# Reordering SyncE's queue, the prologue and the tail, and filling three gaps of TensorE with unused matmuls, in a kernel of cross-attention and routed experts

**Trace summary.** How to read it: one execution, slowest core, us unless ns; L and a number is a source line. 1 busy time by engine, 2 the same in 40 slices (tenths; PEclk the granted TensorE clock), 3 DMA queues, 4 the chain that set the end, 5 groups by cost and what they waited for, 6 DMA issues and landing times. The chain is left out here.

```text
span 1204.9 us, 27620 instructions
## 1 busy us (share of the span) xinstructions
PE 1053.6 (87%) x8003; PEld 919.9 (76%) x8004; DVE 674.5 (56%) x1596; ACT 586.0 (49%) x1423; POOL 609.4 (51%) x864
## 2 busy tenths in 40 slices
PE   4899999999999999999241999999999999999900
PEld 3688888888888888888141899999889999999800
DVE  4555666766676576657224555555555555555563
ACT  3666676666667666666210443434334343434332
POOL 1456677677877767786142234343333434434311
PEclk9999999999999999999665999999999999999965
DMA  9123253444425344242434526236555263622157
GB/s 298 70 88 141 93 187 125 132 166 127 162 105 189 114 131 166 104 165 93 150 122 123 171 35 189 50 60 179 143 134 158 37 166 83 182 50 44 27 157 130
DMA packets 95863, 152.07 MB, mean 126 GB/s; under 512 B 12752, under 2 KB 63312, under 8 KB 95824
## 3 DMA queue, kind: packets, MB, share of 16 engines
q1 hardware_dynamic: 70864, 119.97, 30.1%
q0 software_dynamic: 14448, 21.96, 10.2%
q10 hardware_dynamic: 10512, 9.65, 3.0%
HBM read 86.33 MB, written 65.22 MB: 126 GB/s over the span
## 5 line engine op out<-in xcount | busy, mean ns | idle before, releaser
L607 POOL TENSOR_TENSOR probs<-probs,row_rec 128x512 f32<-128x512 f32 x128 | 132.3, 1039 | 125.0 <-DVE row_rec L818 124.9
L1288 ACT ACTIVATE hid<-hid 128x512 f32<-128x512 f32 x142 | 89.8, 632 | 172.0 <-DVE hid L1350 172.0
L687 ACT ACTIVATE probs<-s_ps,neg_max 128x128 f32<-128x128 f32 x512 | 147.2, 385 | 43.8 <-DVE neg_max L881 43.8
L1414 PE MATMUL yo_ps<-w_hi,hT_hi 128*128 x568 | 165.1, 291 | 2.8 <-issue 1.7
L881 DVE TENSOR_REDUCE neg_max<-s_ps 128x4 f32<-128x512 f32 x128 | 82.5, 686 | 139.3 <-PE s_ps L1013 139.1
L1416 PE MATMUL yo_ps<-w_hi,hT_lo 128*128 x568 | 159.6, 281 | 0.0
L1415 PE MATMUL yo_ps<-w_lo,hT_hi 128*128 x568 | 159.2, 280 | 0.0
L206 POOL TENSOR_TENSOR cells<-cells 128x1 f32<-128x1 f32 x194 | 37.7, 194 | 223.2 <-DMA sum_dram<-y,token 96.5
L1283 ACT ACTIVATE hT_hi<-ht_ps 128x512 fp32r<-128x512 f32 x142 | 77.2, 595 | 118.6 <-PE ht_ps L1451 118.6
L1237 POOL DMA_INDIRECT sum_dram<-y,token x71 | 113.1, 1593 | 40.1 <-issue 32.6
L1350 DVE TENSOR_TENSOR hid<-h_ps,b_all 128x512 f32<-128x512 f32 x142 | 98.2, 692 | 59.6 <-PE h_ps L1416 42.3
(11 more groups left out here) (184 smaller groups left out, 2627.1 us busy)
## 6 DMA issues: line engine op xcount, KB each, us to landing
stage<-in_L_ffn_W SPq DMA_DIRECT2D x16, 1024.0 KB, 6.4
w_split<-piece_hi SPq DMA_DIRECT2D x64, 256.0 KB, 2.2
w_split<-piece_lo SPq DMA_DIRECT2D x64, 256.0 KB, 2.4
w_hi<-w_split SPq DMA_DIRECT2D x32, 512.0 KB, 3.3
w_lo<-w_split SPq DMA_DIRECT2D x32, 512.0 KB, 3.7
tile<-routed_in ACTq DMA_DIRECT2D x69, 129.0 KB, 2.1
tokens<-in_x SPq DMA_DIRECT2D x8, 512.0 KB, 3.6
x_bo<-in_x SPq DMA_DIRECT2D x8, 512.0 KB, 3.7
```

Source lines behind the costliest of these rows:

```text
L607: pool.tensor_tensor(probs[:, m % 2, a, :, :], probs[:, m % 2, a, :, :], row_rec[:, a, :].unsqueeze(2).to_broadcast([P, GB, P]), ALU.mult) ...
L687: last = nc.scalar.activation(probs[:, m % 2, a, b, :], s_ps[:, a, b, :], ACT.Exp, bias=neg_max[:, a, b:b + 1])
L1288: nc.scalar.activation(hid[:, 512 * a:512 * a + 512], hid[:, 512 * a:512 * a + 512], ACT.Gelu).then_inc(h_ready, 1)
L1414: mm(out, a_hi, b_hi, start=start, stop=False)
```

**Starting point.**

| | before |
|---|---|
| median time of three runs | 1206.14 us |
| profiled execution, its time | 1206.9 us |
| span of its trace | 1204.9 us |
| PE (TensorE) busy | 1053.6 us, 87% |
| DVE busy | 674.5 us, 56% |
| ACT busy | 586.0 us, 49% |
| POOL (GpSimd) busy | 609.4 us, 51% |
| mean granted TensorE clock | 0.946 of full |

**Computes.**

```python
def _L0_xattn_ref(x, context, Wq, Wk, Wv, Wo, bo):    # x (32,128,256), context (32,128,192)
    h, dh = (16, 64)
    q = (x @ Wq).reshape(B, Nq, h, dh)
    k = (context @ Wk).reshape(B, Nk, h, dh)
    v = (context @ Wv).reshape(B, Nk, h, dh)
    scores = jnp.einsum('bqhd,bkhd->bhqk', q, k) * scale
    attn = jax.nn.softmax(scores, axis=-1)
    out = jnp.einsum('bhqk,bkhd->bqhd', attn, v).reshape(B, Nq, h * dh)
    return out @ Wo + bo

def _L0_ffn_ref(x, Wg, bg, W1, b1, W2, b2, gamma, beta):    # 8 experts, D 256, H 1024
    logits = jnp.einsum('btd,de->bte', x, Wg) + bg
    top2_vals, top2_idx = jax.lax.top_k(logits, 2)
    scores = jax.nn.softmax(top2_vals, axis=-1)
    onehot = jax.nn.one_hot(top2_idx, E, dtype=x.dtype)
    combine = jnp.einsum('btk,btke->bte', scores, onehot)
    h = jnp.einsum('btd,edh->bteh', x, W1) + b1[None, None]
    h = jax.nn.gelu(h, approximate=False)
    y = jnp.einsum('bteh,ehd->bted', h, W2) + b2[None, None]
    out = jnp.einsum('bted,bte->btd', y, combine)
    return _layer_norm(x + out, gamma, beta)

x = x + _L0_xattn_ref(_layernorm(x, axis=-1), ctx_768, Wq, Wk, Wv, Wo, bo)
x = x + _L0_ffn_ref(_layernorm(x, axis=-1), Wg, bg, W1, b1, W2, b2, gamma, beta)
return x
```

**Modification.**

- SyncE: in the last group, the stores of pieces 4 to 7 are issued ahead of the reload of expert 0's weights instead of behind it.
- Prologue: Wq is loaded and split ahead of Wv; keys and queries are projected before values; the split of Wo moves into step 0 of the first group, and TensorE waits for it at step 3.
- Gaps: three calls of `keep_busy` (28, 12 and 70 matmuls of 512 columns, whose results nobody reads) stand before the transposes of the last routed tokens, between gate and rank, and after the count.
- Tail: the norms are taken in four parts of two groups instead of 2, 3 and 3; for the last two groups the kernel reads `out` back into SBUF ahead of the tail, adds on VectorE, and SyncE stores plainly; six groups keep GpSimd's accumulating DMA.

```diff
@@ -49,7 +49,8 @@
 PIECES = 2 * WIDE // PIECE
 LOADED = 10 * 16
 CONSTS = 10
-TAIL = (2, 3, 3)
+TAIL = (2, 2, 2, 2)
+ADDED = 6
 TAIL_TILES = max(TAIL) * GB
 assert sum(TAIL) == NG
 TILE_BITS = 7
@@ -93,7 +94,7 @@
     return order
 
 
-PRO = ["c0", "c1", "x0", "x1", "k6", "v6", "q6", "k7", "v7", "q7"]
+PRO = ["c0", "c1", "x0", "x1", "k6", "q6", "k7", "q7", "v6", "v7"]
 FIRST, LATER, LAST = ring_order(True, False, True), ring_order(False, True, True), ring_order(False, True, False)
 EPILOG = ["o0", "t00", "t01", "o1", "z0", "z1", "logits", "rank"]
 assert len(LATER) % BANKS == 0
@@ -451,23 +452,26 @@
                     load_w1(after)
                 if more:
                     next_c(g + 2 if isinstance(g, int) else sp.snap(g + 2))
+                for n in range(4, PIECES):
+                    store_piece(g, n)
                 if last:
                     drained(sp, g, ("q5", 0), ("k5", 0), ("v5", 0))
                     for half in piece_stored:
                         sp.wait_ge(half, (NG - 1) * (PIECES // 2) * 32)
                     weights.load(sp, 0)
-                for n in range(4, PIECES):
-                    store_piece(g, n)
                 if not last:
                     load_w2(after)
 
             load_x(0)
             load_c(0)
-            for n, src in ((1, Wk), (0, Wv)):
+            def load_context_weights(n, src):
                 sp.dma_start(stage[:, n, 0:INNER], src[0:P, :]).then_inc(w_in[n], 16)
                 sp.dma_start(stage[0:DH, n, INNER:], src[P:DC, :]).then_inc(w_in[n], 16)
                 sp.dma_start(stage[DH:P, n, INNER:], src[P:DC, :]).then_inc(w_in[n], 16)
+
+            load_context_weights(1, Wk)
             sp.dma_start(wq_stage.rearrange("p (k n) -> p k n", k=KD), Wq.rearrange("(k p) n -> p k n", p=P)).then_inc(w_in[2], 16)
+            load_context_weights(0, Wv)
             sp.dma_start(wo_stage.rearrange("p (k n) -> p k n", k=NM), Wo.rearrange("(k p) n -> p k n", p=P)).then_inc(w_in[3], 16)
             sp.dma_start(bo_all[:, :], bo.rearrange("(a n) -> a n", a=1).to_broadcast([P, D])).then_inc(small_in, 16)
             sp.dma_start(bg_all[:, :], bg.rearrange("(a n) -> a n", a=1).to_broadcast([P, E])).then_inc(small_in, 16)
@@ -477,7 +481,7 @@
             sp.dma_start(routed_in[E * REGION:E * REGION + P, :], pads[:, :]).then_inc(padded, 16)
             sp.dma_start(sum_dram[B * P:B * P + P, :], pads[:, 0:D]).then_inc(padded, 16)
             load_residual(0)
-            sp.wait_ge(w_ready, 2)
+            sp.wait_ge(w_ready, 3)
             load_w1(0)
             load_w2(0)
             next_x(1)
@@ -666,17 +670,21 @@
 
             def projected(g, m):
                 queries(g, m)
-                keys_and_values(g, m)
+                keys(g, m)
+                values(g, m)
 
             def queries(g, m):
 
                 b = filled(act, f"q{m}", g)
                 nc.scalar.activation(qT[:, m % 2, :], ring[:, b, :], ACT.Copy, scale=DH ** -0.5).then_inc(free[b], 1)
 
-            def keys_and_values(g, m):
+            def keys(g, m):
 
                 b = filled(act, f"k{m}", g)
                 nc.scalar.activation(kT[:, m % 2, :], ring[:, b, :], ACT.Copy).then_inc(free[b], 1)
+
+            def values(g, m):
+
                 b = filled(act, f"v{m}", g)
                 at, t = chunk(m) // GB * 512, chunk(m) % GB
                 nc.scalar.activation(v[:, t, at:at + 512], ring[:, b, :], ACT.Copy).then_inc(free[b], 1)
@@ -716,6 +724,8 @@
                     if not (is_first(g) and m < 2):
                         outputs_hi(g, m)
                     exponentials(g, m, 1)
+                    if is_first(g) and m == 0:
+                        late_weights_hi(1, wo_hi, wo_stage)
                     if not (is_first(g) and m < 1):
                         probs_out(g, m)
                     if m == CX_STEP and not is_first(g):
@@ -728,13 +738,14 @@
             context_hi(-1)
             weights_hi(1, wk_hi, wk_end)
             tokens_hi(-1)
+            late_weights_hi(0, wq_hi, wq_stage)
+            keys(-1, NM - 2)
             weights_hi(0, wv_hi, wv_end)
-            late_weights_hi(0, wq_hi, wq_stage)
-            keys_and_values(-1, NM - 2)
             queries(-1, NM - 2)
-            keys_and_values(-1, NM - 1)
-            late_weights_hi(1, wo_hi, wo_stage)
+            keys(-1, NM - 1)
             queries(-1, NM - 1)
+            values(-1, NM - 2)
+            values(-1, NM - 1)
             turn(0)
             turn(1)
             with act.Fori(2, NG - 1) as g:
@@ -886,6 +897,8 @@
                     if not (is_first(g) and m < 2):
                         outputs_lo(g, m)
                     sums_of(g, m, 1, link)
+                    if is_first(g) and m == 0:
+                        late_weights(1, wo_lo, wo_hi, wo_stage)
                     if m == X_STATS_STEP and not is_last(g):
                         token_statistics(g + 1 if isinstance(g, int) else dve.snap(g + 1), link)
                     if m == X2_STEP and not is_first(g):
@@ -905,9 +918,8 @@
             context_lo(-1)
             weights_lo(0, 1, wk_lo, wk_hi, wk_end)
             tokens_lo(-1)
+            late_weights(0, wq_lo, wq_hi, wq_stage)
             weights_lo(1, 0, wv_lo, wv_hi, wv_end)
-            late_weights(0, wq_lo, wq_hi, wq_stage)
-            late_weights(1, wo_lo, wo_hi, wo_stage)
             turn(0, link)
             turn(1, link)
             first_links = link.n
@@ -1001,6 +1013,23 @@
                 mm(ring[:, bv, :], cT_end_hi[:, t], wv_end[:, half], start=False, stop=False)
 
                 mm(ring[:, bk, :], wk_end[0:DH, cols], cT_end_lo[0:DH, :], start=False, stop=True).then_inc(full[bk], 1)
+                mm(ring[:, bv, :], cT_end_lo[DH:P, t], wv_end[DH:P, half], start=False, stop=True).then_inc(full[bv], 1)
+
+            def project_keys(g, m):
+
+                cols = slice(chunk(m) * P, chunk(m) * P + P)
+                bk = take(pe, f"k{m}", g)
+                three(ring[:, bk, :], wk_hi[:, cols], wk_lo[:, cols], cT_hi[:, :], cT_lo[:, :], True, False)
+                mm(ring[:, bk, :], wk_end[:, cols], cT_end_hi[:, :], start=False, stop=False)
+                mm(ring[:, bk, :], wk_end[0:DH, cols], cT_end_lo[0:DH, :], start=False, stop=True).then_inc(full[bk], 1)
+
+            def project_values(g, m):
+
+                c = chunk(m)
+                bv = take(pe, f"v{m}", g)
+                t, half = slice(c % GB * P, c % GB * P + P), slice(c // GB * 512, c // GB * 512 + 512)
+                three(ring[:, bv, :], cT_hi[:, t], cT_lo[:, t], wv_hi[:, half], wv_lo[:, half], True, False)
+                mm(ring[:, bv, :], cT_end_hi[:, t], wv_end[:, half], start=False, stop=False)
                 mm(ring[:, bv, :], cT_end_lo[DH:P, t], wv_end[DH:P, half], start=False, stop=True).then_inc(full[bv], 1)
 
             def scores(g, m):
@@ -1041,6 +1070,8 @@
             def project_out(g, m, fresh):
 
                 j = (m - 3) % NM
+                if is_first(g) and m == 3:
+                    pe.wait_ge(w_ready, 4)
                 drained(pe, g, earlier("o", m, 1))
                 if j == 0 and fresh:
                     pe.wait_ge(x2_ready, 2 * g)
@@ -1094,6 +1125,11 @@
                     mm(ring[:, b, t * E:t * E + E], before[:, :], chosen[:, t, :], start=True, stop=False)
                     i = mm(ring[:, b, t * E:t * E + E], ones_b[:, :], sums[:, t, :], start=False, stop=True)
                 i.then_inc(full[b], 1)
+
+            def keep_busy(n):
+
+                for _ in range(n):
+                    mm(s_ps[:, 1, :, :], wo_hi[:, 0, 0:P], xT_hi[:, 0, :], start=True, stop=True)
 
             def turn(g):
                 for m in range(NM):
@@ -1124,15 +1160,17 @@
             transpose_context(-1, 0)
             transpose_tokens(-1, 0)
             drained(pe, -1, ("c0", 0), ("c1", 0))
+            pe.wait_ge(w_ready, 1)
+            project_keys(-1, NM - 2)
+            drained(pe, -1, ("x0", 0), ("x1", 0))
             pe.wait_ge(w_ready, 2)
-            project_context(-1, NM - 2)
-            drained(pe, -1, ("x0", 0), ("x1", 0))
+            project_tokens(-1, NM - 2)
+            project_keys(-1, NM - 1)
+            project_tokens(-1, NM - 1)
             pe.wait_ge(w_ready, 3)
-            project_tokens(-1, NM - 2)
-            project_context(-1, NM - 1)
-            project_tokens(-1, NM - 1)
+            project_values(-1, NM - 2)
+            project_values(-1, NM - 1)
             pe.wait_ge(small_in, 64)
-            pe.wait_ge(w_ready, 4)
             turn(0)
             turn(1)
             with pe.Fori(2, NG - 1) as g:
@@ -1144,12 +1182,16 @@
             weigh_values(NG, 1)
             project_out(NG, 1, False)
             project_out(NG, 2, False)
+            pe.wait_ge(expd, NG * (2 * NM))
+            keep_busy(28)
             transpose_routed(NG)
             gate(NG)
+            keep_busy(12)
             rank(NG)
 
```

(35 more changed lines are left out.)

**Predicted.** TensorE was taken to set the pace over most of the span, but not where the change touches. Terms: 1206.1 - 29 (stall) - 6 (clock) - 6 (prologue) - 7 (tail) + 1.5 (last store) = 1159.6 us; predicted 1159, range 1152 to 1168.

**Effect.** Run time went down by 2.9%.

The changed kernel took 1170.64 us, the median of four runs (1169.31 to 1172.95), beside 1206.06 us for the kernel before: a ratio of 0.9709, 95% interval 0.969 to 0.9727, so 35.4 us less. Timed once more at a later time it took 1168.97 us beside 1201.48 us: 0.9738 (0.972 to 0.9756), 32.5 us less. The profiled execution of after took 1169.31 us, its span is 1167.5 us; it is 1.3 us faster than its median, and the profiled execution of before (1206.9 us) is 0.8 us slower than its own, so the traces differ by 37.4 us where the medians differ by 35.4 us. PE was busy for 1075.2 us (92%); the mean granted clock is 0.974.

A forecast was written before the change was run, and what follows sets the result against it.

The forecast's parts named there:

- the stall that the order of SyncE's queue made: End of attention: with piece stores ahead of the reload, piece 6 follows at about 576 us; about -29 us.
- the overlap at the start of the experts: Routing to experts: reload ends near 615 us, expert 0 needed near 625 us; SyncE's last store behind it costs 1 to 2 us.
- the clock's 6 us: After attention: without stall and with filler, transposes through first expert matmuls run near full clock; about -6 us.
- The prologue: Start: first scores near 27 us instead of 35.09 us, 4 us of splitting returning inside the first group; about -6 us.
- The tail: End: six accumulating stores at 4 us each, two plain ones beside them, extra VectorE addition, ending near 1197 us; about -7 us.
- The way to the other side: Routing: half-clock fillers take 47 us, not 25, late reload costs 30 us, no prologue or tail gain: about 1209 us; slower 0.02.

**Why the prediction was right in its direction and wrong in its size.**

I had forecast 1159 us, 47 us less, in a range of 1152 to 1168 us. The kernel took 1170.6 us, 35.4 us less in the medians of the first timing and 32.5 us less in the second.

Some marks in the traces are used here: the last products are GpSimd's last two products of probabilities in attention; the first scatter is the first of the eight by which it writes the last group's tokens to the regions of their experts; the tile loads bring the first routed tokens back, and the first expert's transposes wait for them. The reload is the chain of eight loads, 4 MB, that brings expert 0's split weights back.

- **The main cause of the gain is the stall that the order of SyncE's queue made**, and that step was right. While attention runs GpSimd also splits expert weights in pieces, and it stood for 29.47 us ahead of one of the last pieces, whose buffer came free only when a store behind the reload was done; the last products came behind that piece. In the trace of the changed kernel this part is 29.4 us shorter; forecast were 29. The same edit alone in the kernel before gave 1180.07 us beside 1208.62 us, 28.5 us less, though it also brings the late reload with it.
- **The step that failed most is the overlap at the start of the experts.** I had the reload end near 615 us with expert 0 needed near 625 us, took 1 to 2 us for the last store behind it, and added the clock's 6 us as a gain of its own. Together that made 4.5 us less from the last products on; up to the first expert's transposes the traces have 50.4 us in one profile and 48.4 us in the other, where it was 48.9 us before. What matters is not when expert 0's weights are needed but when the stores behind the reload are done: store of z, four pads and store of x2 were issued at 613.9 to 621.5 us, and the tile loads that wait for them at 625.2 us, 22.9 us after the first scatter in place of 13.9 us. The reload began 8.4 us later than before, not 11, but beside the scatters and pad stores its loads were issued over 29.6 us in place of 23.8 us. With the reload cut to eight columns per load and no waits between the loads the kernel took 1163.85 us beside 1168.97 us, 5.1 us less, of which 1.5 us in the two profiles lie far ahead of the reload; from the last products to the experts it was then 46.0 us in place of 48.4 us. Its place in the queue and its traffic are not told apart: with z, all pads and x2 stored from ScalarE the kernel took 1171.3 us beside 1208.62 us, the same ratio within its interval. The store of x2 then took 6.5 us to land and not 2.9 us, and ScalarE needed 10.84 us to issue the eight pad stores ahead of it.
- **The prologue was sized at 6 us; it gives about 3.** The first scores start 5.2 us earlier (29.93 us against 35.09 us) and I had said 8. Of that, 2.3 us go in the first group, where the split of Wo now stands: VectorE's part takes 2.36 us ahead of the next step's maxima, TensorE then waits 2.12 us at 41.8 us and its next matmuls start some 0.43 us apart, as at half clock. With the old prologue put back, the end of attention moved by 3.07 us.
- **The clock's 6 us were partly won and did not reach the end.** From the last products to the first scatter it is 4.6 and 3.8 us less in the two profiles of the changed kernel. The edit of the piece stores alone gave 2.2 us of it. The fillers add between 0.1 and 2.4 us, by five profiles with them beside 27.8 us without. But the tile loads wait for the reload's successors in SyncE's queue, so what was won ahead of them was waited away. That the first expert matmuls would run near full clock failed too: the late tiles left TensorE idle from 616.7 to 627.3 us, the granted clock of 620 to 630 us was 0.59, and those matmuls start 0.43 us apart again. With the three calls of filler taken out the kernel had the ratio 0.9703 to the kernel before, with them 0.9709 and 0.9738: no gain that the timing shows. No run takes them out where the reload is not in the way, so what they are worth there stays open.
- **The tail was sized at 7 us; it gives some 4 to 6.** From the last accumulating scatter of the experts to the end it is 50.3 us in place of 56.0 us in the first pair of traces, 50.2 to 50.5 us in the six profiles with the new tail and 54.7 to 56.0 us in the two with the old; no run changes the tail alone. I had the last accumulating stores and the two plain ones side by side and ending at 1197 us of the old time line. The last two accumulating stores and the two plain ones are issued within 6 us (1154.6 to 1160.6 us), and the span ends at 1167.5 us.
- The sum by the trace: -2.9 - 29.4 - 4.6 + 6.2 - 1.0 - 5.7 = -37.4 us. It is 9.1 us short of the 46.5 us of my terms: 4.7 us stand at the reload, 3.1 at the prologue, 1.3 at the tail and 0.4 at the clock, and the stall gave 0.4 more than I had said. The division between reload and clock is one of bookkeeping, as an earlier first scatter lengthens the part behind it, and the 1.0 us of the experts' part is less than what it varies by, 489.9 to 493.8 us in eight profiles. The medians differ by 2 us less than the traces, as the profiled execution of before was 0.8 us slower than its median and that of after 1.3 us faster.
- The way to the other side was a mechanism that does occur, at a small size. The 12 fillers between gate and rank took 3.03, 4.34, 4.59, 5.47 and 5.47 us in the five profiles with filler, where full clock makes 2.8 us and half clock 5.2 us, and in the slower ones the rank waited for them. The 70 after it ran at or near full clock, 16.6 to 16.8 us, within their gap. The 1209 us that I had named for this way are also added up wrongly: they are reached with the 30 us of the reload and nothing won at clock, prologue and tail (1206.1 - 29 + 1.5 + 30 = 1208.6 us), and the 22 us by which fillers at half clock are longer are not in them.

The Trainium skill, "TensorE: Matmul & The Clock Gate", section "Why this matters for your kernels", advises against idle gaps between bursts of matmuls because the clock falls back. The traces agree in part: in the ten microseconds around the gate 0.50 was granted without filler and 1.00, 0.83, 0.83 and 0.71 in four profiles with it. So the fillers held the clock up, but in full only once.

**What to carry to other kernels.**

When a long chain of loads and some short stores share one issuing queue, look at what waits for each of them, in both orders: putting the short stores first removed 29 us of stall, and the chain then held back the next stores in the same queue, so that the loads waiting for them came 22.9 us after the first scatter in place of 13.9 us. A gain on a path that then waits for another does not add to the sum: here what was won in clock ahead of those loads did not reach the end. Moving the late stores to another engine's queue gained nothing here: they landed later beside the chain, and the other queue was long too. Filler matmuls shorten only what lies on the path, and here they shortened it by 0.1 to 2.4 us where they were.

**What the runs showed of the hardware that was not expected.**

- At the end of the first block there is a wait that SyncE's queue doesn't set. Where the tile loads came early (the kernel before, and the reload emptied), SyncE waited 3.2 us for TensorE's sequencer, and the experts started 5.0 us after the tile loads were issued; in the changed kernel's two profiles that wait was 0.2 and 0.4 us and the experts started 2.1 and 2.2 us after the tile loads. What TensorE's sequencer waited for in turn, no run separates.
- The same filler does not always take the same time. After the 16 matmuls of 8 columns of the gate, with 1.1 and 0.8 us of idle time shortly ahead of it, the 12 fillers of 512 columns took 3.03 us in one profile of the changed kernel and 4.59 us in the other, with 1.00 and 0.83 granted in the ten microseconds around them.
- A store of 512 KB took 2.9 to 4.9 us to land in the seven profiles in which SyncE issued it and 6.5 us in the one in which ScalarE issued it 2 us behind the reload's last load.
